# Last expert of the second layer: one PSUM bank, one completion signal and one scatter per row tile

## What was changed

The diff touches the last of the eight experts only. TensorE writes its four output tiles to four banks (2 to 5), which held the hidden layer's pieces, and signals after each. VectorE computes the row indices of the scatter first, then takes each tile by itself through the same arithmetic, in instructions of 256 elements a partition instead of 1024. ScalarE makes the mask tile by tile, and GpSimd scatters each tile on that tile's signal. The other seven experts keep their code.

```diff
--- before.py
+++ after.py
@@ -537,9 +537,12 @@
                 else:
                     gp.wait_ge(S["out_stored"], 16 * (NC + 1))
                     for e in range(E1):
-                        gp.wait_ge(S["f_final"], e + 1)
+                        if e < E1 - 1:
+                            gp.wait_ge(S["f_final"], e + 1)
                         for t in range(ST):
                             rws = P if t < ST - 1 else STAIL
+                            if e == E1 - 1:
+                                gp.wait_ge(S["f_final"], E1 + t)
                             gp.indirect_dma_start(out, bass.IndirectOffsetOnAxis(ap=oidx[0:rws, t:t + 1], axis=0), y1[0:rws, t, :], None,
                                                   bounds_check=N - 1, oob_is_err=False).then_inc(S["out_placed"], 16)
 
@@ -800,7 +803,10 @@
                                 misfits(e - 1)
                             if 2 <= m < 2 + ST and e + 1 < E1:
                                 slot_row(e + 1, m - 2)
-                    misfits(E1 - 1)
+                    for t in range(ST):
+                        rws = P if t < ST - 1 else STAIL
+                        ac.wait_ge(S["f_y_scaled"], E1 + t)
+                        ac.activation(unfit[0:rws, t, :], y1[0:rws, t, :], ACT.Abs, scale=0.0).then_inc(S["f_unfit"], 1)
 
 
         @block.vector
@@ -1231,7 +1237,7 @@
                     with v.Fori(0, NB0 // TURN0) as q:
                         turn(q)
                 else:
-                    for e in range(E1):
+                    for e in range(E1 - 1):
                         s, b = e % 2, xb1[e % 3]
                         v.wait_ge(S["out_placed"], 16 * ST * e)
                         v.wait_ge(S["f_y_in_psum"], e + 1)
@@ -1254,6 +1260,37 @@
                         do(v.copy_predicated(y1, unfit.bitcast(I32), high))
                         do(v.tensor_tensor(y1, y1, b[:, :, 0:D], ALU.add))
                         v.sem_inc(S["f_final"], 1)
+
+                    e = E1 - 1
+                    s, b = e % 2, xb1[e % 3]
+                    v.wait_ge(S["out_placed"], 16 * ST * e)
+                    v.wait_ge(fx_in[e % 3], 32 * (e // 3 + 1))
+                    do(v.tensor_scalar(oid[:, 0, :], b[:, :, C_ID], 0.0, FAR, ALU.is_equal, ALU.mult))
+                    do(v.scalar_tensor_tensor(oid[:, 1, :], b[:, :, C_ID], -1.0, oid[:, 0, :], ALU.add, ALU.add))
+                    do(v.tensor_copy(oidx[:], oid[:, 1, :]))
+
+                    def scaled(t):
+                        rws = P if t < ST - 1 else STAIL
+                        y = y1[0:rws, t, :]
+                        v.wait_ge(S["f_y_in_psum"], E1 + t)
+                        do(v.tensor_tensor(y, ps[0:rws, (2 + t) * B:(2 + t) * B + D], b21[0:rws, s, :], ALU.add))
+                        do(v.tensor_scalar(y, y, b[0:rws, t, C_PRB:C_PRB + 1], None, ALU.mult))
+                        v.sem_inc(S["f_y_scaled"], 1)
+
+                    def placed(t):
+                        rws = P if t < ST - 1 else STAIL
+                        y, hi_, lo_ = (z[0:rws, t, :] for z in (y1, high, low))
+                        ch.link(v.tensor_scalar(hi_, y, 0.0, 1.0e4, ALU.is_gt, ALU.mult))
+                        do(v.tensor_scalar(lo_, y, 0.0, -1.0e4, ALU.is_lt, ALU.mult))
+                        do(v.tensor_tensor(hi_, hi_, lo_, ALU.add))
+                        v.wait_ge(S["f_unfit"], E1 + t)
+                        do(v.copy_predicated(y, unfit[0:rws, t, :].bitcast(I32), hi_))
+                        do(v.tensor_tensor(y, y, b[0:rws, t, 0:D], ALU.add))
+                        v.sem_inc(S["f_final"], 1)
+
+                    for t in range(ST):
+                        scaled(t)
+                        placed(t)
 
 
         @block.tensor
@@ -1564,12 +1601,14 @@
                             turned(e + 1)
                         pe.wait_ge(S["f_hidden_written"], e * MT + (MT + 4))
                         pe.wait_ge(S["f_y_written"], e + 1)
+                        apart = e == E1 - 1
                         for t in range(ST):
                             rws = P if t < ST - 1 else STAIL
-                            o_ = ps[0:rws, 6 * B + t * D:6 * B + (t + 1) * D]
+                            at = (2 + t) * B if apart else 6 * B + t * D
                             for m in range(MT):
-                                i = mm(o_, h1[:, m, t * P:t * P + rws], w21[:, s, m, :], start=m == 0, stop=m == MT - 1)
-                        i.then_inc(S["f_y_in_psum"], 1)
+                                i = mm(ps[0:rws, at:at + D], h1[:, m, t * P:t * P + rws], w21[:, s, m, :], start=m == 0, stop=m == MT - 1)
+                            if apart or t == ST - 1:
+                                i.then_inc(S["f_y_in_psum"], 1)
 
 
 def kernel(**inputs):
```

## What the kernel has to compute

```python
C = max(1, math.ceil(CAPACITY_FACTOR * T / E))          # 489 rows per expert
buf = jnp.zeros((E, C, D)).at[idx, pos_safe].set(x, mode='drop')
hmid = jax.nn.relu(jnp.einsum('ecd,edf->ecf', buf, w1) + b1[:, None, :])   # F = 1024
ybuf = jnp.einsum('ecf,efd->ecd', hmid, w2) + b2[:, None, :]               # D = 256
y_tok = ybuf[idx, pos_g] * (prb * kept)[:, None]
y = jnp.nan_to_num(y, nan=0.0, posinf=10000.0, neginf=-10000.0)
x = x + y
```

## The kernel as it stood

| | before |
|---|---|
| time, median of 3 runs | 1824.89 us (1824.72 to 1827.17) |
| time of the profiled execution | 1825.91 us |
| span of its profile | 1824.2 us |
| TensorE busy | 1338.6 us (73%) |
| VectorE busy | 750.1 us (41%) |
| ScalarE busy | 376.9 us (21%) |
| GpSimd busy | 923.8 us (51%) |
| granted TensorE clock, mean | 0.847 |

### Profiler output for the unedited kernel

One profiled execution on the slowest core, in us unless ns is written; L12 is line 12 of the kernel. 1 busy time (PEld: TensorE's weight loads), 2 busy tenths in 40 slices (PEclk: granted clock), 3 DMA queues, 4 the chain that ended last, 5 costly groups with the idle time before them and its releaser, 6 DMA issues.

```text
span 1824.2 us, 22488 instructions
## 1 busy us (share of the span) xinstructions
PE 1338.6 (73%) x5630; PEld 1051.0 (58%) x5631; DVE 750.1 (41%) x1712; ACT 376.9 (21%) x591; POOL 923.8 (51%) x922
## 2 busy tenths in 40 slices
PE   4777888889888756078147787777899782499994
PEld 3656666667666645077125565655678572267663
DVE  7974455454443356111422123555554242031322
ACT  3422222222100023023232211000000041233421
POOL 2137777777777710500557777777777302201101
PEclk8989899999898865578568998888999985699997
DMA  8523333333343300288433434333333203332310
GB/s 307 214 70 112 95 114 107 99 112 98 97 129 101 104 21 1 97 247 268 128 120 117 131 118 133 112 114 115 100 100 98 55 0 133 134 113 91 133 56 22
DMA packets 103887, 205.99 MB, mean 113 GB/s; under 512 B 18560, under 2 KB 66127, under 8 KB 102812
## 3 DMA queue, kind: packets, MB, share of 16 engines
q0 software_dynamic: 42768, 115.15, 21.8%
q1 hardware_dynamic: 61068, 90.26, 14.7%
HBM read 161.04 MB, written 45.86 MB: 113 GB/s over the span
## 4 chain that ended last, share of the span: by engine, by line
PE 42%; POOL 21%; DVE 12%; issue 12%; ACT 4%; DMA 3%; DVEq 2%; SPq 2%; POOLq 1%; ACTq 0%
POOL ring L504 18%; PE ps L1388 11%; PE ps L1571 6%; PE ps L1561 6%; PE ps L1370 3%; PE ps L1277 2%; POOL slots L529 2%; DVE Wk L995 2%; PE ps L1504 2%; DVE m L992 2%; PE ps L1303 2%; PE ps L1271 1%; POOL ring L536 1%; PE ps L1484 1%; PE ps L1528 1%
## 5 line engine op out<-in xcount | busy, mean ns | idle before, releaser
L504 POOL DMA_INDIRECT ring<-table,src x784 | 793.4, 1012 | 252.0 <-issue 247.4
L1388 PE MATMUL ps<-ring,oh 128*128 x2336 | 585.9, 412 | 128.8 <-DVE oh L926 85.9
L1388 PEld LDWEIGHTS ps<-ring,oh 128*128 128x128 f32 x2336 | 477.1, 208 | 232.2 <-issue 152.5
L926 DVE TENSOR_TENSOR oh<-iota,dst 128x512 f32 x292 | 197.9, 692 | 440.4 <-PE ps L1388 344.3
L543 POOL DMA_INDIRECT out_dram<-Wk,oidx x32 | 31.5, 985 | 218.4 <-DVEq L1256 211.1
L1571 PE MATMUL ps<-ring,acc 128*128 128x256 f32 (+1 forms) x512 | 112.6, 381 | 0.8 <-ACT acc L798 0.8
L1561 PE MATMUL ps<-xT,ring 128*128 128x489 f32 x256 | 108.3, 582 | 1.1 <-issue 1.1
L1571 PEld LDWEIGHTS ps<-ring,acc 128*128 128x128 f32 (+1 forms) x512 | 94.3, 185 | 17.4 <-ACT acc L798 1.5
L1271 PE MATMUL ps<-ident,XN 128*128 128x128 f32 x200 | 35.9, 346 | 90.8 <-ACT XN L589 59.1
L1238 DVE TENSOR_TENSOR Wk<-ps,lng 128x768 f32<-128x768 f32 x8 | 7.7, 958 | 212.3 <-PE ps L1571 212.3
L536 POOL DMA_INDIRECT ring<-yslots,gidx x25 | 25.9, 1036 | 120.4 <-DMA yslots<-TE 113.1
(11 more groups left out here) (290 smaller groups left out, 1735.8 us busy)
## 6 DMA issues: line engine op xcount, KB each, us to landing
ring<-w_dram SPq DMA_DIRECT2D x16, 1024.0 KB, 7.2
ring<-table,src POOLq DMA_INDIRECT x784
slots<-acc SPq DMA_DIRECT2D x4, 1792.0 KB, 8.2
xT<-xnT_d SPq DMA_DIRECT2D x10, 640.0 KB, 4.6
ring<-ew_dram SPq DMA_DIRECT2D x32, 192.5 KB, 2.8
acc<-ew_dram SPq DMA_DIRECT2D x24, 192.5 KB, 2.9
xnT_d<-xT SPq DMA_DIRECT2D x7, 640.0 KB, 3.8
slots<-acc SPq DMA_DIRECT2D x4, 1040.0 KB, 10.7
```

The source lines that it names most:

```text
L504: gp.indirect_dma_start(ring4[:, g % R, j, 0:D], None, table[L], bass.IndirectOffsetOnAxis(ap=src[:, t:t + 1], axis=0)).then_inc(slot_in[g ...
L926: v.tensor_tensor(oh[:, GH * h:GH * (h + 1), :], iota[:, bass.ds(w128, P)].unsqueeze(1).to_broadcast([P, GH, P]), dst[:, bass.ds(g4 + GH * ...
L1388: i = mm(ps[:, bass.ds(((n + n0) % 2) * B + 6 * B, AP_)], oh[:, j, :], ring[:, bass.ds((g % R) * (GT * AP_) + j * AP_, AP_)], start=j == 0 ...
```

## Timing with the edit

The kernel now needs 0.54% less time.

| | before | after |
|---|---|---|
| time, median of 7 runs each | 1824.72 us (1820.11 to 1827.17) | 1813.39 us (1809.44 to 1819.18) |
| ratio | | 0.9946, 95% interval 0.9926 to 0.9965 |
| span of the profile | 1824.2 us | 1811.6 us |
| first output matmul of the last expert | 1787.31 us | 1783.69 us |
| from there to the end of the span | 36.89 us | 27.91 us |

The ratio is 9.9 us of 1824.72 (6.4 to 13.5). The last row of the table is the sharper measure: everything that the change touches on the chain lies in that stretch, and there it saves 36.89 - 27.91 = 8.98 us. The other 3.62 us between the two profiles lie ahead of it.

The account below looks back on a forecast made before the run. One chain was taken to bound the kernel: the last expert's output matmuls, VectorE's finishing, GpSimd's scatters, the end. Savings of 5.3 + 3.9 = 9.2 us from 1824.9 gave 1815.8, predicted as 1816 us, between 1812.5 and 1819.5.

Parts of the forecast that it names:

- VectorE's part: From last matmul to GpSimd's release: 8.27 us shrinks to 3.0 as only the fourth tile stays behind; 5.3 us go.
- the scatters' part: GpSimd after its release: one scatter left instead of four, 3.86 us go; 0.77 us from release to first scatter stays.
- the end: Stretch from the last scatter's end at 1815.28 us to the span's end at 1824.2 stays.
- seven instructions of 256 elements: VectorE on the fourth tile: four of two tensors at 0.415 us, three with a scalar at 0.348; 2.70 us.
- The gaps: Between VectorE's instructions on the fourth tile: about 0.3 us, making 3.0 us of the 2.70.
- No queue on VectorE: Under the output matmuls: VectorE's 3.0 us a tile is under the 3.52 us between tiles, so none builds up.
- The landing of the previous expert's scatters: VectorE waits for it; scatters land 2.1 to 3.5 us after issue, so the fourth tile is not held up.
- ScalarE's mask: On the fourth tile: 0.59 us, hidden under the middle three of VectorE's instructions.
- A slowdown of VectorE while GpSimd prepares a scatter: Risk behind the matmuls: VectorE slower while the scatter of the tile before is prepared, costing about 1 us.
- way to no gain: In the long stretches before: a different pattern of the granted clock, worth 0.6% or 11 us, would make it 1827.

## Afterwards

### Why the prediction was right

The main cause is that only one of four tiles is left behind the last matmul. From the first of the last expert's 64 output matmuls to the end, the kernel took 36.89 us before and 27.91 us after, 8.98 us less, of which 5.11 us are VectorE's part, 3.80 us the scatters' part and 0.08 us the end. The first two were shown apart by runs.

1. **VectorE's part.** The prediction let it shrink from 8.27 to 3.0 us, 5.3 us gained; it became 3.16, 5.11 gained. The estimate of 2.70 us for seven instructions of 256 elements was 2.76 in the trace: a sum of two tensors took 0.424 us (0.415 was taken), the predicated copy 0.444 (0.415 was taken). That it came so near is in part luck: the two comparisons with constants were taken at 0.348 us and take 0.29, so that with all scatters held back until the four tiles were finished, and GpSimd idle, the seven were busy for 2.57 us. A slowdown of 0.19 us that the sum left out made up for it. The gaps were 0.40 us where 0.3 was taken. Of the gain, about 0.24 us (an estimate) come from moving the three index instructions under the matmuls, which the prediction did not name. Each further tile behind the last matmul costs about 3 us: with the tiles two to a bank and a signal for each pair, VectorE's part was 6.07 us, and the kernel ran at 0.9972 of before.
2. **The scatters' part.** The prediction took away three steps from one scatter's start to the next, 3.86 us; the part went from 5.61 to 1.81 us, 3.80 us. From GpSimd's release to the start of its first scatter there were 0.83 us instead of the 0.77 that were kept. With the tiles finished apart and GpSimd waiting for all four, the part was 5.61 us again, the whole stretch 31.55 us, and the time 0.9974 of before.
3. **No queue on VectorE.** A tile leaves TensorE every 3.52 us, and the prediction gave VectorE 3.0. In the trace VectorE waited for each later tile, 0.39 to 0.52 us. The landing of the previous expert's scatters, which it also waits for, came 1785.33 us into the span, 2.2 us before the first tile was taken up.
4. **The cost of short instructions**, which the prediction didn't put beside the gain. The same four-bank, tile-by-tile code with TensorE's signal held back to the last matmul needed 12.42 us on VectorE where the long instructions took 8.27 with the index instructions among them, and the kernel ran at 0.9994 (0.9984 to 1.0003) of before. So the split by itself gives nothing; the overlap that it allows is the gain. The trace of before already shows the price: an addition of two tensors of 1024 elements takes 1.22 us, of 256 elements 0.42 us, so four short ones are about 1.7 us, an estimate. The Trainium skill ("VectorE: DVE Perf Modes", section "The TRN2 errata — SBUF-src ops pay a fixed extra latency per instruction") gives the time of a float32 addition of two tensors of N elements as (N + 151) / 0.96 ns, which would be 1.224 us and 0.424 us. The traces agree: adding the residual rows took 1.23 us with 1024 elements before and 0.425 us with 256 after.
5. **Two small sizes were off.** ScalarE's mask was taken at 0.59 us from another kind of activation and took 0.42; hidden either way. A slowdown of VectorE while GpSimd prepares a scatter stood outside the sum, put at about 1 us; it was 0.19 us on the last tile, the difference between 3.16 us and the 2.97 us with all scatters held back until the four tiles were finished.
6. **The end** of 8.92 us behind the last scatter's preparation was said to stay, for which no reason was given, and was 8.84. The three further kernels have 8.87, 8.93 and 8.92, so it held with one scatter behind VectorE's last signal or with four. What fills it was not looked into.

The measured median is 11.3 us under that of before, 2.3 more than the stretch gives. The two profiles differ by 3.6 us ahead of the change. The first scatter of rows to the first layer's experts starts at 734.1 us before and 730.5 us after:

```profile
L529 POOL DMA_INDIRECT slots<-acc,sidx x25: 983/984/1936, 734.1 to 766.1; - x25
...
L529 POOL DMA_INDIRECT slots<-acc,sidx x25: 983/984/1936, 730.5 to 762.4; - x25
```

From it to the last expert's output matmuls both take 1053.2 us. In the three further kernels, whose code is the same up to the last expert, that scatter starts at 732.5, 733.2 and 729.1 us and those matmuls at 1788.7, 1789.2 and 1781.1 us, so both stretches vary, the second of them from 1052.0 to 1056.2 us. The start of the last stretch thus moves by 8 us from one execution to another, and the 3.6 us there are no effect of the change that any run shows. What makes it vary was not looked into. The prediction's way to no gain, another pattern of the clock in the long stretches, did not occur: the mean granted clock was 0.847 before and 0.846 after.

The range of 1812.5 to 1819.5 held the median of 1813.39. But the forecast sum was 1815.8, the median of before moved between two sets of runs from 1824.72 to 1821.44, and the 2.3 us beyond the stretch are unexplained, so that the time alone hit the range proves little. The stretch is what bears the mechanism out: 9.2 us forecast, 8.98 measured. It also agrees with the ratios. What the stretches save gives 0.9951 for the kernel after, 0.9971 with the scatters held back, 1.0002 with TensorE's signal held back and 0.9967 with the tiles two to a bank, and each lies in the interval of its measured ratio.

### What to carry to other kernels

Where a producer ends the program and its consumers work on all of its output at once, give the pieces signals of their own; the gain is what lies behind the last piece for all pieces, less what lies there for one, stage by stage: here 8.27 - 3.16 on VectorE and 5.61 - 1.81 on GpSimd. This was shown with consumers that take less for a piece than the producer (3.0 against 3.52 us); with a slower one, a queue would build up ahead of the last piece, which no run tried. And it pays only where the work is really hidden, since the pieces together cost more (12.42 against 8.27 us). When an effect is half a per cent, compare the stretch that the change touches: its length came within 0.3 us of what was forecast in four kernels, while its start moved by 8 us.

### What the runs showed of the hardware that was not expected

Preparing a scatter on GpSimd can lengthen a VectorE instruction that runs beside it. On the last tile of the kernel after, GpSimd prepares the third scatter from 1798.16 to 1799.14 us, and VectorE's comparison of 256 elements (L1283) takes 0.50 us (timeline of VectorE: start, length):

```profile
1798.27 0.35 DVE L1277 TENSOR_SCALAR Wk<-Wk,Kb 105x256 f32<-105x256 f32 x1
1798.77 0.50 DVE L1283 TENSOR_SCALAR Hs<-Wk 105x256 f32<-105x256 f32 x1
1799.19 0.27 DVE L1284 TENSOR_SCALAR acc<-Wk 105x256 f32<-105x256 f32 x1
```

With the scatters held back to the end, the same instruction (L1280 there) has GpSimd idle beside it and takes 0.29 us:

```profile
1803.23 0.35 DVE L1274 TENSOR_SCALAR Wk<-Wk,Kb 105x256 f32<-105x256 f32 x1
1803.73 0.29 DVE L1280 TENSOR_SCALAR Hs<-Wk 105x256 f32<-105x256 f32 x1
1803.94 0.28 DVE L1281 TENSOR_SCALAR acc<-Wk 105x256 f32<-105x256 f32 x1
```

It does not happen beside every preparation: in the kernel that holds TensorE's signal back to the last matmul, one comparison of the second tile took 0.45 us, but the last two tiles ran beside a preparation each, and their comparisons stayed at 0.29 us. Six comparisons were lengthened in three kernels, to 0.39 to 0.50 us. They started 0.61 to 0.71 us after a preparation's start, and each ended 0.11 to 0.13 us after that preparation's end. Those that started up to 0.50 us after a preparation's start were not lengthened.

The Trainium skill ("SBUF — State Buffer", section "Who interferes with whom") says that VectorE and GpSimd share one pair of ports by an exclusive lock, which VectorE's faster modes need, and that the one who comes second is blocked. The ends just behind the preparation's end fit that rule, but only if a preparation holds the ports in its last part alone, as the comparisons at its start were not lengthened; that the lock is the cause was not tested.
